# Order of the attention's steps written out as a string, and the PSUM banks divided three to four instead of four to three

### Which function is being tuned?

```python
def _mhsa(X, ln_g, ln_b, Wq, bq, Wk, bk, Wv, bv, Wo, bo):
    mu = jnp.mean(X, axis=-1, keepdims=True)
    var = jnp.mean(jnp.square(X - mu), axis=-1, keepdims=True)
    Xn = (X - mu) * jax.lax.rsqrt(var + EPS) * ln_g + ln_b
    Q = split_heads(Xn @ Wq + bq)
    K = split_heads(Xn @ Wk + bk)
    V = split_heads(Xn @ Wv + bv)
    scores = jnp.einsum('bhqd,bhkd->bhqk', Q, K) / jnp.sqrt(jnp.float32(D_HEAD))
    scores = jnp.where(causal, scores, jnp.float32(-jnp.inf))
    A = jax.nn.softmax(scores, axis=-1)
    AV = jnp.einsum('bhqk,bhkd->bhqd', A, V)
    return merge_heads(AV) @ Wo + bo

def _L0_ffn_ref(input, SU_ug, SU_dp, Wscale_ug, Wscale_dp, W_up, W_gate, W_down):
    x = fwht(x * SU_ug) / SCALE              # Walsh-Hadamard transform
    x_up = x @ W_up.T * (Wscale_ug[:INTER] * SCALE)
    x_gate = x @ W_gate.T * (Wscale_ug[INTER:] * SCALE)
    x = jax.nn.silu(x_gate) * x_up
    x = fwht(x * SU_dp) / SCALE
    return x @ W_down.T * (Wscale_dp * SCALE)

x = x + attention(layernorm(x));  x = x + ffn(layernorm(x))
```

### What was edited?

`plan()` and its rules go. The order is a string with one letter for each step: m a maxima step, e an exponential, a a product with V, p a weight preparation, t the transpose of the maxima, n `norm`, o `oT`, q `oproj`, x `xh2`, y `x2T`, w a weight split, u and d the first feed-forward block's up/gate and down steps. Which step of its kind a letter means is the next one of its list, so the same steps are done, once each. `psS` has three banks instead of four and `psT` four instead of three, so the feed-forward's fourth bank is now in `psT` and a wait of its second `ug` step for the old bank goes. Within a query tile the maxima's heads come as 1, 0, 3, 2 (the diagonal jobs as odd heads, then even heads). The matmuls of odd heads read partitions 64 and up, those of even heads the lower ones. The first `psS` step on bank 2 no longer waits for the projections' last bank read (the first `psT` step does still).

```diff
@@ -36,8 +36,8 @@
 C_G, C_B, C_BQ, C_BK, C_SUG, C_SDP, C_WUG, C_WDP = 0, 2, 4, 6, 8, 10, 18, 34
 NCOLS = 36
 
-SRING = 4
-TRING = 3
+SRING = 3
+TRING = 4
 PARTS = 6
 PREP_ROUNDS, PREP_FIRST = 24, 16
 
@@ -58,9 +58,9 @@
     width = (rem + 1) * P
     per = min(PAIRS, BW // width)
     jobs = [(tuple(range(2 * p + m, 2 * (p + per) + m, 2)), full * BW, width, 0, True)
-            for p in range(0, PAIRS, per) for m in range(2)]
+            for p in range(0, PAIRS, per) for m in (1, 0)]
     for f in range(full):
-        for h in range(HG):
+        for h in (1, 0, 3, 2):
             jobs.append(((h,), f * BW, BW, 1 + f, False))
     return jobs
 
@@ -78,128 +78,80 @@
 
 
 
-FFN_FIRST = [("wsplit", 0), ("wsplit", 1), ("ug", 0), ("wsplit", 2), ("wsplit", "down"), ("ug", 1), ("wsplit", 3),
-             ("ug", 2), ("wsplit", 4), ("down", 0), ("ug", 3), ("wsplit", 5), ("down", 1), ("wsplit", 6), ("ug", 4),
-             ("down", 2), ("wsplit", 7), ("ug", 5), ("down", 3), ("ug", 6), ("down", 4), ("ug", 7), ("down", 5)]
-FOLLOWS = {"rowmax": ("rowmaxT", 10), "avout": ("norm", 6), "norm": ("oT", 7), "oT": ("oproj", 7),
-           "oproj": ("xh2", 18), "xh2": ("x2T", 7)}
-WEIGHT = {"ug": 6, "down": 3}
-AV_AFTER = HG - 1
-AHEAD = 12 * BW
-PREP_FROM = 4 * BW
-def max_cols(s):
-    heads, _, width, _, _ = max_jobs(s[2])[s[3]]
-    return len(heads) * width
-def exp_cols(b, j):
-    return BW - max(j - TPB * b, 0) * P
-def plan():
-    maxima, done, firsts, e, n = [], [], [], 0, 0
-    for g, b in TURNS:
-        for i in range(b * TPB, (b + 1) * TPB):
-            maxima += [("max", g, i, k) for k in range(len(max_jobs(i)))]
-        firsts.append(e)
-        e += sum(exp_cols(b, j) for j in range(TPB * (b + 1))) * HG
-        done.append(sum(max_cols(s) for s in maxima))
-    ends = {}
-    for s in maxima:
-        ends[s[1], s[2] // TPB] = s
-    need = [(e, min(m + AHEAD, done[-1])) for e, m in zip(firsts, done)]
-    steps, due, waiting = [], [], list(FFN_BLOCKS)
-    preps = list(range(PREP_ROUNDS))
-    at = {"max": 0, "exp": 0}
...
-    def one_av(unit):
-        g, b, j = unit
-        put(("av",) + unit)
-        if j == TPB * (b + 1) - 1:
-            put(("avout", g, b))
-    owed, before = 0.0, None
-    for unit in UNIT_LIST:
-        g, b, j = unit
-        for h in range(HG):
-            e = at["exp"]
-            while at["max"] < max(m for x, m in need if x <= e):
-                one_max()
-                if preps and preps[0] < PREP_FIRST and at["max"] > PREP_FROM:
-                    one_prep()
-            if j + h == 0:
-                pay(1000, ("rowmaxT", g, b))
-            put(("exp",) + unit + (h,))
-            at["exp"] += exp_cols(b, j)
-            if before and h == AV_AFTER:
-                one_av(before)
-            owed += max([(m - at["max"]) / (x - e) for x, m in need if x > e] + [0.0]) * exp_cols(b, j)
-            while maxima and owed >= max_cols(maxima[0]) / 2:
-                owed -= max_cols(maxima[0])
-                one_max()
-            if h == 1 and preps and (preps[0] < PREP_FIRST or (b == BLOCKS - 1 and j % 2)):
-                one_prep()
-        before = unit
-    one_av(before)
-    cut = len(steps)
-    for step in FFN_FIRST:
-        put(step)
-    while due:
-        pay(1000)
-    return steps, cut
-ORDER, CUT = plan()
-TAIL = set(ORDER[CUT:])
+STEPS = (
+    "mmmmmmmmmmmpmmpmmptmmmpmmpmmpmmpmemeememempmmpmmeeempememmammeeempmmeematmmempmmpmmpmememeaameeeemne"
+    "maemmeemameeeemmmeemememememammeeeemaemeeemmammeemeammammpmmmpmmmatmmnmmmmmmeeeemmemmeeememaemmeemam"
+    "eeeemmammeemaemmeeemmeememmeemammeeeemammeeemaemmeeemammeemammeeemeaeemmeepmmpmmpmpmmpmmpmmptmmpmmam"
+    "mmammeeenememeememeteemmmeaemmeeeammmeeeameeeemmammeeeemammmeeeamememeeememammeeeemammmeeeatmmeeeema"
+    "mmeemeeaemmemeaemmeemeaeeeemmaeemmeeammeamemeemneeemmeammeeeemaememeaemmeaemmeeenememaemmeemaeeemmem"
+    "ammeeeemmeemtammmeeeeameeeemmaemmeeemeaemmeemameeeemnmeaemmeemameeeemmaeemmeemamememeemeeemmmaemmeem"
+    "ammeeemammeemeamemeemeeememammammammmemmmmmmmeetmmmammmnmmeeeemmemmeteeemmmeaeeemmeammmeeeeammeeemea"
+    "eeemmmaeeemmeaeeemmmaeeemmemaeemmeemaemmeemeteememmammeeeemaeeemmmaeeeemmmaeeeemmaeemmeeammeamemeemn"
+    "eeemmeaeeemmemaeeeemmeemamemeamemeeenmemeammmeeeameemmeaemmemeetmeeemmeammeemeaemmeeeeemmaemeeemmamm"
+    "eameeeemnemameemmeammeeemaemmemeammmeeeaemmeemameeeemmaeemmeemamemeeemmeeemeemeemammammmmmaemmmmmmma"
+    "tmmnmmmmmmeeeemmemmeeememameemmeaemmeeemammeeeemammeeemammeeeemmememaemmeemaeeemmemaeemmeemaemmeemee"
+    "memammeeeemammeeemamemeeemammeeammmeeeetmemmammammnmeeeemmemememeaemmeemeaeemmeemaemeeemmaeemmeemame"
+    "eeemmaeemmeemaeeemmeaemmeemeaeemmeeaeemmmeeaemmeemetememmeeaemmemeeeaeeemmemeeeamememeaemmeeememaeem"
+    "meemanemmeeeaoameeeemqemmeeeaeeaemmeeeatxeeemmeaeeyeeeeaaeeeemmmeeeamememeeaaeemmeenaeeeetoeeaaeeeeq"
+    "eeeeaeeeaeeeeeeeaxeeaaeeeyneeeeaaeeeeoaa")
+LAST_STEPS = (
+    "nwwuwwuqwuwduwdxwudywudoudqudxy")
+W_STEPS = [0, 1, 2, "down", 3, 4, 5, 6, 7]
+def order():
+    turns = {c: list(TURNS) for c in "tn"}
+    chain = {c: list(FFN_BLOCKS) for c in "oqxy"}
+    maxima = [("max", g, i, k) for g, b in TURNS for i in range(b * TPB, (b + 1) * TPB)
+              for k in range(len(max_jobs(i)))]
+    exps = [("exp",) + u + (h,) for u in UNIT_LIST for h in range(HG)]
+    units, preps, splits = list(UNIT_LIST), list(range(PREP_ROUNDS)), list(W_STEPS)
+    ups, downs = list(range(IC)), list(range(IC))
+    steps = []
+    for c in STEPS + LAST_STEPS:
+        if c == "m":
+            s = maxima.pop(0)
+            steps.append(s)
+            turn = s[1], s[2] // TPB
+            if not maxima or turn != (maxima[0][1], maxima[0][2] // TPB):
+                steps.append(("rowmax",) + turn)
+        elif c == "e":
+            steps.append(exps.pop(0))
+        elif c == "a":
+            g, b, j = units.pop(0)
+            steps.append(("av", g, b, j))
+            if j == TPB * (b + 1) - 1:
+                steps.append(("avout", g, b))
+        elif c == "p":
+            n = preps.pop(0)
+            steps.append(("prep", n))
+            if n < PREP_FIRST // 2 and n % 2:
+                steps.append(("fold", n // 2))
+        elif c in "tn":
+            steps.append(({"t": "rowmaxT", "n": "norm"}[c],) + turns[c].pop(0))
+        elif c == "x":
+            steps.append(("xh2", chain[c].pop(0)))
+        elif c in "oqy":
+            b = chain[c].pop(0)
+            steps += [({"o": "oT", "q": "oproj", "y": "x2T"}[c], b, k) for k in range(2)]
+        elif c == "w":
+            steps.append(("wsplit", splits.pop(0)))
+        elif c == "u":
+            steps.append(("ug", ups.pop(0)))
+        elif c == "d":
+            steps.append(("down", downs.pop(0)))
+    return steps
+ORDER = order()
+TAIL = set(ORDER[ORDER.index(("wsplit", 0)):])
 
 W_NO = {s[1]: n + 1 for n, s in enumerate(s for s in ORDER if s[0] == "wsplit")}
 
@@ -352,7 +304,7 @@
         psA = ctx.enter_context(nc.psum_tensor("psA", [P, BW], f32))
         psM = psS[:, 2, :]
 
-        ps4 = [psT[:, 0, :], psT[:, 1, :], psT[:, 2, :], psS[:, 3, :]]
+        ps4 = [psT[:, n, :] for n in range(TRING)]
 
 
         scr = nc.dram_tensor("scr", (2, 2, D, SEQ), f32, kind="Internal").ap()
@@ -1104,7 +1056,6 @@
             def s_bank(s):
                 if S_NO[s] == 2:
                     pe.wait_ge(v_ready, TILES // 2)
-                    pe.wait_ge(bank_read, len(QK_ROUNDS))
                 if S_PREV[S_NO[s]] is not None:
                     pe.wait_ge(s_read, S_PREV[S_NO[s]] + 1)
                 return psS[:, S_BANK[S_NO[s]], :]
@@ -1250,8 +1201,6 @@
                     if s[1] == 0:
                         pe.wait_ge(s_read, S_NO["x2T", FFN_BLOCKS[0], DC - 1] + 1)
                         pe.wait_ge(t_read, len(T_STEPS))
-                    if s[1] == 1:
-                        pe.wait_ge(s_read, s_last(3) + 1)
                     pe.wait_ge(wsplit, W_NO[s[1]] + 1)
                     up_gate(0, s[1])
                 elif s[0] == "down":
```

### What does the profiler show before the change?

The page is one execution under the profiler, slowest core; times in us unless marked ns, Lnnn a source line. Parts: engine busy times, 40 slices in busy tenths (PEclk is TensorE's granted clock), DMA queues, the critical chain, the costliest instruction groups (busy, mean ns, idle before and its releaser), DMA issues.

```text
span 713.2 us, 11147 instructions
## 1 busy us (share of the span) xinstructions
PE 667.2 (94%) x4253; PEld 385.5 (54%) x4257; DVE 488.9 (69%) x900; ACT 403.6 (57%) x817; POOL 103.7 (15%) x155
## 2 busy tenths in 40 slices
PE   2999999999999899999999999999998889999997
PEld 1885444445434445444344444345343677888886
DVE  5866788998877788987778896667342675333333
ACT  3544344666777666776676777776656352333222
POOL 4106050601002101002101011020213100000000
PEclk9999757999999989999989999999887999999999
DMA  6986058000006700006800004000000000000000
GB/s 194 349 270 208 2 74 105 2 1 3 2 1 89 91 1 3 2 2 79 101 1 2 1 1 135 1 2 1 3 0 1 1 0 1 30 1 30 0 30 30
DMA packets 19661, 33.02 MB, mean 46 GB/s; under 512 B 2276, under 2 KB 12552, under 8 KB 18440
## 3 DMA queue, kind: packets, MB, share of 16 engines
q1 hardware_dynamic: 19608, 32.30, 20.8%
HBM read 21.32 MB, written 10.49 MB: 45 GB/s over the span
## 4 chain that ended last, share of the span: by engine, by line
PE 74%; DVE 11%; DMA 6%; ACT 5%; issue 2%; SPq 1%; POOL 0%; DVEq 0%
PE psA L1166 17%; PE psS L1127 13%; PE psT L1150 13%; PE psT L1032 11%; DVE pmax L855 6%; DMA QA<-mrows 5%; PE psS L1032 5%; ACT PR L745 4%; PE psA L1201 3%; PE psS L1201 3%; PE psS L1135 2%; PE psS L1231 1%; PE psT L1081 1%; PE psS L1175 1%; PE psA L1032 1%
## 5 line engine op out<-in xcount | busy, mean ns | idle before, releaser
L855 DVE TENSOR_REDUCE pmax<-psS 128x1 f32<-128x512 f32 (+3 forms) x576 | 344.7, 655 | 85.5 <-PE psS L1127 48.4
L745 ACT ACTIVATE PR<-psT 128x512 f32<-128x512 f32 (+3 forms) x640 | 299.6, 539 | 152.5 <-PE psT L1150 150.1
L1150 PE MATMUL psT<-QA,KA 50*128 50x512 f32 (+3 forms) x640 | 226.1, 440 | 13.2 <-ACT PR L745 10.3
L1127 PE MATMUL psS<-KA,QA 48*128 48x512 f32 (+3 forms) x640 | 198.6, 434 | 1.7 <-DVE pmax L855 0.9
L1127 PEld LDWEIGHTS psS<-KA,QA 48*128 48x128 f32 x640 | 99.1, 195 | 126.2 <-DVE pmax L855 99.8
L1166 PE MATMUL psA<-PR,VG 128*32 128x512 f32 (+3 forms) x1280 | 158.7, 570 | 1.5 <-POOL PR L624 1.5
L1150 PEld LDWEIGHTS psT<-QA,KA 50*128 50x128 f32 x640 | 105.8, 195 | 80.0 <-ACT PR L745 66.7
L624 POOL TENSOR_SCALAR_AFFINE_SELECT PR<-PR 128x512 f32<-128x512 f32 x64 | 40.8, 637 | 171.8 <-ACT PR L745 171.4
L714 ACT ACTIVATE sg<-psT,cols 128x512 f32<-128x512 f32 x32 | 22.0, 689 | 69.2 <-PE psT L1032 39.2
L1166 PEld LDWEIGHTS psA<-PR,VG 128*32 128x32 f32 x1280 | 25.7, 110 | 39.8 <-issue 22.4
L1032 PE MATMUL psT<-X2h,UGh 128*128 128x512 f32 x96 | 38.9, 405 | 4.9 <-DVE UGl L950 3.6
(11 more groups left out here) (147 smaller groups left out, 768.2 us busy)
## 6 DMA issues: line engine op xcount, KB each, us to landing
scr<-parts SPq DMA_DIRECT2D x16, 512.0 KB, 4.6
QA<-scr SPq DMA_DIRECT2D x18, 256.0 KB, 12.3
KA<-scr SPq DMA_DIRECT2D x18, 256.0 KB, 15.8
xin<-L_attn_X SPq DMA_DIRECT2D x4, 512.0 KB, 6.4
X<-L_attn_X SPq DMA_DIRECT2D x1, 2048.0 KB, 9.3
out<-yst SPq DMA_DIRECT2D x4, 512.0 KB, 3.8
QA<-scr SPq DMA_DIRECT2D x24, 64.0 KB, 3.7
KA<-scr SPq DMA_DIRECT2D x24, 64.0 KB, 3.1
```

The source lines that it names most:

```text
L745: nc.scalar.activation(PR[:, u % PRING, h, off:BW], psT[:, n % TRING, off:BW], ACT.Exp, scale=float(DH) ** -0.5).then_inc(t_read, 1)
L855: nc.vector.tensor_reduce(pmax[:, TURN_NO[g, i // TPB] % 2, i % TPB, heads[0]:heads[-1] + 1:2, slot], psS[:, S_BANK[S_NO[s]], 0:len(heads) ...
L1127: last = nc.tensor.matmul(bank[:, n * width:(n + 1) * width], QA[at, g % 2, h // 2, i * P:(i + 1) * P], KA[at, g % 2, h // 2, k0:k0 + widt ...
L1150: nc.tensor.matmul(psT[:, T_NO[s] % TRING, off:BW], KA[at, g % 2, h // 2, j * P:(j + 1) * P], QA[at, g % 2, h // 2, b * BW + off:(b + 1) * ...
```

### How fast was the old version?

| | |
|---|---|
| Time, median of 3 runs | 720.62 us (717.04 to 721.97) |
| Profiled execution, its own time | 715.16 us |
| Span of the profile | 713.2 us |
| Granted TensorE clock, mean of the span | 0.952 |
| TensorE busy / weight loads | 667.2 us (94%) / 385.5 us (54%) |
| VectorE busy | 488.9 us (69%) |
| ScalarE busy | 403.6 us (57%) |
| GpSimd busy | 103.7 us (15%) |
| Chain that ended last | TensorE 74%, VectorE 11%, DMA 6%, ScalarE 5% |

### Faster or slower?

Faster: a run takes 3.8% less time than it did.

The changed kernel takes 692.64 us in the median (689.65 to 693.08), against 718.87 us for the kernel before beside it: ratio 0.9622, 95% interval 0.9573 to 0.9671. Its profile spans 691.2 us instead of 713.2, at a mean granted TensorE clock of 0.911 instead of 0.952: it is faster although TensorE was given fewer cycles per microsecond. Where later sections give several runs of a kernel, the median is of all of them, and ratios and clocked times are of the runs outside the chip's slower state.

The account below looks back on a forecast made before the run. The prediction took TensorE to bound the attention. From 720.6 us it subtracted 3 (fourth bank) and 7 (attention's end) and added 2 (maxima's three banks): about 712.5 us, between 700 and 725 in eight of ten cases.

Parts of the forecast that it names:

- TensorE is busy for 72 of 74 us at the full clock, so little can come back in the middle.: Attention, 266 to 340 us: TensorE busy 72.2 of 74 us, no matmuls removed, so only a small gain there.
- The fourth exponential bank returns 3 us of the 10.3 us that TensorE waited for ScalarE.: Middle of the attention: a fourth bank returns about 3 of 10.3 us that exponentials' matmuls waited for ScalarE.
- At the end of the attention, where the maxima ran out, 7 us come back.: Attention's end, 500 to 556 us: maxima kept among exponentials recover 7 us of the 11.9 us lost to the clock.
- Three banks for the maxima cost 2 us.: Long runs of maxima, at the start and each change of group: VectorE sets the pace, charged 2 us.
- The alternation of heads is worth nothing.: Order of heads in the attention: its alternation was valued at nothing in the forecast.
- The strongest way to a slower kernel: dips of the clock at the changes of group.: Changes of group: maxima over three banks leave TensorE gaps; four 3 us clock dips, no end gain, make 732 us.

### Why was the prediction wrong?

The forecast was 712.5 us (700 to 725). The measured time was 692.6, 3.8% below the kernel before, where 1.1% was forecast. The direction was right and the size too small by a factor of about three. The steps, in the order of the forecast:

**"TensorE is busy for 72 of 74 us at the full clock, so little can come back in the middle."** This is the step that failed. Busy time was taken for work done, and cycles that could come back inside the busy time were put at nothing. The matmuls that write the scores (for the row maxima and for the exponentials) contract only 48 or 50 rows, those of even heads on the lower 64 partitions and those of odd heads on the upper ones, and two that follow each other on different halves overlap almost wholly. In the changed kernel at the full clock, six of them of 512 columns between two products with V take 0.90 us where they make three pairs (16 places). With only the order of the heads put back they take 1.14 us where they need a fourth round (14 places), and with the maxima dealt to repeat the half in use 1.36 us where they need a fifth (4 places); in a round two neighbours on different halves go together. The starts of single matmuls scatter more: 450 consecutive pairs of 512 columns on different halves start a median of 31.5 ns apart in the changed kernel (some 3 ns within a pair, 0.23 us and more from pair to pair, 131 ns in the mean) and 41 on the same half 271 ns; before, it was 85 ns (429 pairs) and 335 ns (73 pairs). One such matmul counts about 0.48 us as busy although a pair can follow every 0.235 us, so part of a delay left no idle time in the profile: in one key tile an exponential's matmul came 0.39 us later than that and showed 0.23 us of idle. From each score or mask matmul's start to the next start on TensorE, the attention spent 300.1 us before and 271.6 after, and the whole attention, from first maximum to last product, went from 496.4 to 469.2 us. With each stretch weighted by the granted clock, the exponentials' matmuls alone went from 146.4 to 100.4 us, the other kinds together from 516.9 to 514.5: the gain lies in matmuls that had looked full. The Trainium skill, TensorE: Matmul & The Clock Gate, section "The mechanism", says that weight loads overlap running matmuls only when their row groups differ. The 0.2 us that each further round costs in these runs agree with it; the overlap of the loads was not read by itself.

**"The fourth exponential bank returns 3 us of the 10.3 us that TensorE waited for ScalarE."** Mis-sized. The visible wait fell from 10.3 to 0.3 us, but most waiting for a bank stood in the weight loads of the exponentials' matmuls: 66.7 us before and 63.0 after, between 60 and 640 us. What the bank is worth shows with the string alone. With the string kept and only the exponentials' ring cut from four banks to three, those weight loads waited 117.7 us for ScalarE instead of 63.0, and the span times the granted clock rose from about 630 to 677 us. The kernel took 759.7 us where the kernel before took 711.0 (ratio 1.073, 95% interval 1.064 to 1.082).

**"At the end of the attention, where the maxima ran out, 7 us come back."** The place was right and the size not. The last group of heads, from its first exponential's matmul to the last one, took 86.7 us instead of 116.7. Its 20.5 us at the half clock went altogether, which is worth 10.2 us and is near what the forecast priced. The other 19.8 us are cycles (106.5 to 86.7 us in span times granted clock), 15.0 of them in the exponentials' matmuls, and these the forecast had put at nothing. That both the string and the banks are in it is seen in the same stretch of two other kernels: 105.6 us (103.8 in span times clock) for the string with the old banks, 106.2 (99.4) for the new banks and heads with the planned order.

**"Three banks for the maxima cost 2 us."** Here the order decides. With the planned order, three banks for the maxima and four for the exponentials (and the new order of heads), the weight loads of the maxima waited 125.9 us for VectorE instead of 99.8, and the kernel took 763.6 us, 7.5% slower than before, at a lower clock (0.876 to 0.890) and no more cycles. With the string they waited only 73.2 us with the same three banks. Giving them their fourth bank back, at the price of one of the exponentials, took 4.6 us off that and put 59 us onto the waits for ScalarE.

**"The alternation of heads is worth nothing."** Wrong. With only the heads of the maxima put back to 0, 1, 2, 3 the kernel took 729.2 us (ratio to the kernel before 0.994 to 1.038, so not told from it in real time), and its span times clock rose by about 10 us over the changed kernel; with the maxima dealt so that they repeat the half in use, it rose by 21. Counting along the list of score and mask matmuls, with nothing else between the two and the two mask matmuls of a bank as one, 591 neighbours changed halves and 667 did not before; after, 887 did and 385 did not.

**"The strongest way to a slower kernel: dips of the clock at the changes of group."** Dips came, but not there and not from runs of maxima over three banks: the half clock does not fall on a change of group after the start (the groups begin at 207, 320 and 435 us). It comes inside groups 1 and 2, where the exponentials of the third turn of 512 queries wait 6.0 and 6.6 us for the DMA that brings their row maxima. TensorE's clock is halved from 233 to 250 and from 346 to 356 us. In group 1 the transpose of these maxima starts at 226.5 us, and the exponentials ahead of them have all started at 231.8; before, the same two were at 225.2 and 246.0 us, and the exponentials waited 0.9 us. The kernel before had 6.8 us at the half clock near each of these turns. The first of the two, in stretches of the changed kernel (busy us of PE, PEld, DVE, ACT and POOL, granted clock, DMA share, GB/s), ahead of the stop and in it:

```profile
226.00:232.00 6.00, 5.95 (x46) 2.44 (x45) 5.35 (x10) 4.43 (x14) 2.12 (x4) 1.00 0.98 116
232.00:238.00 6.00, 0.06 (x1) 0.01 (x1) 1.30 (x3) 0.33 (x2) 0.64 (x1) 0.58 0.57 68
```

and at the half clock, after it, and at a half clock again:

```profile
233.00:250.00 17.00, 11.98 (x62) 5.64 (x66) 6.70 (x12) 7.51 (x15) 0.11 (x1) 0.50 0.14 16
250.00:274.00 24.00, 23.58 (x165) 9.84 (x157) 21.98 (x37) 15.18 (x34) 1.91 (x3) 1.00 0.00 1
274.00:291.00 17.00, 16.90 (x88) 10.59 (x87) 13.32 (x28) 6.26 (x13) 1.47 (x5) 0.50 0.01 3
```

TensorE stood from 232 to 238 us and then ran at 1.2 GHz until 250. The half clock of the last row, 274 to 291 us, has 16.9 of 17 us busy, so idle time by the profile does not explain it; what brought it, and the 41 us at half clock from 59 to 100 us at the start and 13.7 us from 386 to 400, was not settled. These three cost 35.9 of the 61.5 us that the clock cost in the changed kernel, the two dips after the DMA 13.6. Groups 1 and 2 were 4.7 and 8.1 us longer in real time than before, though 8.9 and 0.4 us shorter in span times clock.

**The main cause.** The exponentials' matmuls take fewer cycles: from each one's start to the next start on TensorE 100.4 us instead of 146.4, weighted by the granted clock. The string lays two or more exponentials in a row at 178 places (73 before), heads 0 and 1 and heads 2 and 3 beside each other so that they pair on the two halves of the array, and the fourth exponential bank lets TensorE run through such a row with hardly a visible wait for ScalarE (0.3 us, against 23.5 with that bank alone taken away). It is an interaction. In the same measure the exponentials' matmuls took 138.4 us with only the fourth exponential bank taken away, 138.9 with the string and the old banks, and 139.1 with the new banks and heads and the planned order; with only the heads put back it was 110.1. In span times granted clock the whole kernel went from 679.0 to 629.7 us, 49 less; with the string and the old banks it was about 674, with the new banks and heads and the planned order about 672 (the kernel before beside them 676 to 684). Of the 49 us the clock took back 27 (it cost 34 us before and 61 after), which leaves the 22 us between the two spans. Some of this split is of the measure, as span times clock falls with the clock: in the kernel before from 684.3 us at 0.971 to 672.5 at 0.928. That neither half alone won anything in real time (749.7 and 763.6 us against 713.5) is measured. The new banks without the new heads under the planned order were not tried, nor was a string with an earlier transpose of the row maxima ahead of the third turn of groups 1 and 2, and why the clock was lower is open.

### What carries over to other kernels?

A TensorE that is 97% busy by the profile was not full here, where its matmuls use half of the rows or fewer: look at the distance from start to start, and at what the weight loads wait for, before calling it the bound. The order of steps and the length of each ring of PSUM banks are one decision: here either half of the change alone took 5 to 8% more time, and both together 4% less. Compare variants by span times granted clock too, since the schedule that needed fewer cycles here was also granted fewer of them; but keep to differences well over the 12 us by which that measure moved with the clock in one kernel.

### What did the runs show of the hardware that was not expected?

The granted clock differed between variants of the same arithmetic: 0.950 to 0.975 for the kernel before on the chips of the experiments, 0.91 for the changed one, which ran on another, 0.876 to 0.909 for the variants with one part undone, and 0.84 with two banks for the maxima. It was also low where TensorE was busy throughout (16.9 of 17 us at the half clock from 274 to 291 us in the changed kernel). Span times granted clock spread about half as much as real time: over all fourteen runs of the kernel before on those two chips it was 672.5 to 684.3 us, real time 703 to 727 us.
